# Offset convolution on four 64x64 tiles, own bank first, and its input made in two parts

### What is the reference?

```python
offsets = lax.conv_general_dilated(x, kernel, window_strides=(1, 1), padding='SAME', ...) + bias   # 3x3, 64 -> 128 channels
offs = jnp.transpose(offsets, (0, 3, 1, 2)).reshape(b * c, h, w, 2)
coords = offs + grid            # clipped to the image
frac = coords - floor(coords)
vals_t = vals_lt + (vals_rt - vals_lt) * frac[..., 0]
vals_b = vals_lb + (vals_rb - vals_lb) * frac[..., 0]
mapped = vals_t + (vals_b - vals_t) * frac[..., 1]
x = x + mapped
```

### What does the change do?

A convolution chunk is computed with 64x64 tiles in place of 128x128 and 64x128 ones: first each half of the rows of the array adds into its own bank, and after a wait for that each half adds into the other bank. It begins once both banks have been emptied. `conv_input` is called in two parts, with `shares` between them, and `reaches` stands one product and one weighing later in VectorE's order.

```diff
--- before.py
+++ after.py
@@ -667,6 +667,7 @@
         s_xc = sem("conv_input_ready")
         s_xd = sem("sample_input_ready")
         s_pl = sem("difference_rows_ready")
+        s_own = sem("conv_own_bank_done")
         s_cv = sem("conv_pair_done")
         s_off = sem("offsets_ready")
         s_u = sem("shifts_ready")
@@ -767,23 +768,38 @@
             pe.matmul(ps[:, 5, 0:B], avg[:], mvs[:, :, 1], start=True, stop=True)
             pe.matmul(ps[:, 6, 0:B], dif[:], mvs[:, :, 0], start=True, stop=True).then_inc(s_g, 1)
 
+            def go():
+
+                pe.sem_inc(s_go, 1)
+
+            def taps(m, q, k, x, row, e, start, stop):
+
+                half = slice(C * e, C * e + C)
+                y = 2 * RC * q + RC * k + (2 - e if row else 0)
+                for h in range(2):
+                    out = slice(C * h, C * h + C)
+                    mm = pe.matmul(ps[out, k, 0:LC], wc[half, 3 * row + x, out], xc[half, y:y + RC, x:x + W], start=start, stop=stop)
+                return mm
+
             def convolve(m, q, first=True, second=True):
 
-                banks = [ps[:, k, 0:LC] for k in range(2)]
+
                 if first:
-                    if q == 0:
-                        pe.wait_ge(s_xc, m + 1)
-                    for k in range(2):
-                        wait(pe, s_off, 2 * (CH * m + q) - 1 + k)
-                        y = 2 * RC * q + RC * k
+                    if q < 2:
+                        pe.wait_ge(s_xc, 2 * m + q + 1)
+                    wait(pe, s_off, 2 * (CH * m + q))
+                    go()
+                    for row in range(2):
                         for x in range(3):
-                            pe.matmul(banks[k], wc[:, x, :], xc[:, y:y + RC, x:x + W], start=(x == 0), stop=False)
+                            taps(m, q, 0, x, row, 0, row + x == 0, False)
+                            mm = taps(m, q, 1, x, row, 1, row + x == 0, False)
+                    mm.then_inc(s_own, 1)
                 if second:
+                    pe.wait_ge(s_own, CH * m + q + 1)
+                    go()
                     for x in range(3):
-                        for k in range(2):
-                            y = 2 * RC * q + RC * k + 2 - k
-                            half = slice(C * k, C * k + C)
-                            mm = pe.matmul(banks[k], wc[half, 3 + x, :], xc[half, y:y + RC, x:x + W], start=False, stop=(x == 2))
+                        taps(m, q, 0, x, 0, 1, False, x == 2)
+                        mm = taps(m, q, 1, x, 0, 0, False, x == 2)
                     mm.then_inc(s_cv, 1)
 
             def add(bank, sign, left, right, start, stop):
@@ -794,10 +810,6 @@
                     pe.matmul(ps[half, bank, 0:HC], sign[half, half], left[half], start=start, stop=stop)
                     mm = pe.matmul(ps[other, bank + 1, 0:HC], sign[half, half], right[half], start=start, stop=stop)
                 return mm
-
-            def go():
-
-                pe.sem_inc(s_go, 1)
 
             def row_sum(c, r, products, plus):
                 bank = 2 + 2 * ((5 * c + r) % 2)
@@ -875,12 +887,18 @@
             def scaled(dst, src, part):
                 return act.activation(dst, src, ACT.Identity, bias=aheadc[part, 1:2], scale=aheadc[part, 0:1])
 
-            def conv_input(m):
-                act.wait_ge(s_ah, 48 * (m + 1))
-                wait(act, s_cv, CH * m)
-                scaled(xc[:, 1:H, 1:1 + W], ahead[:, 1:H, 0:W], slice(0, P))
-                scaled(xc[0:C, H:H + 1, 1:1 + W], ahead[0:C, H:H + 1, 0:W], slice(0, C))
-                scaled(xc[C:P, 0:1, 1:1 + W], ahead[C:P, 0:1, 0:W], slice(C, P)).then_inc(s_xc, 1)
+            SPLIT = 2 * RC + 2
+
+            def conv_input(m, part):
+
+                if part == 0:
+                    act.wait_ge(s_ah, 48 * (m + 1))
+                    wait(act, s_cv, CH * m)
+                    scaled(xc[C:P, 0:1, 1:1 + W], ahead[C:P, 0:1, 0:W], slice(C, P))
+                    scaled(xc[:, 1:SPLIT, 1:1 + W], ahead[:, 1:SPLIT, 0:W], slice(0, P)).then_inc(s_xc, 1)
+                else:
+                    scaled(xc[:, SPLIT:H, 1:1 + W], ahead[:, SPLIT:H, 0:W], slice(0, P))
+                    scaled(xc[0:C, H:H + 1, 1:1 + W], ahead[0:C, H:H + 1, 0:W], slice(0, C)).then_inc(s_xc, 1)
 
             def sample_input(m, p):
                 wait(act, s_pl, 2 * (m - 1))
@@ -931,12 +949,14 @@
                 act.drain()
                 act.activation(w[:, :, 1:3, :], w[:, :, 1:3, :], ACT.Identity, bias=1.0, scale=-1.0).then_inc(s_wt, 1)
 
-            conv_input(0)
+            conv_input(0, 0)
+            conv_input(0, 1)
             sample_input(0, 0)
             for q in range(CH):
                 offsets(0, 0, q)
-            conv_input(1)
+            conv_input(1, 0)
             shares(0, 0, 0)
+            conv_input(1, 1)
 
             def body(i, first, last):
                 for p in range(2):
@@ -959,9 +979,11 @@
                         offsets(m + 1, 1 - p, 3)
                     middle(N + 3, p, 3)
                     if not last:
-                        conv_input(m + 2)
+                        conv_input(m + 2, 0)
                     if follows:
                         shares(m + 1, 1 - p, 0)
+                    if not last:
+                        conv_input(m + 2, 1)
 
             pairs(act, body)
 
@@ -1180,11 +1202,11 @@
                         products(m, p, c, 0)
                         if not (start and c == 0):
                             weigh(N4, before, 2)
-                        if c == 2:
-                            reaches(m, p)
                         products(m, p, c, 1)
                         if not (start and c == 0):
                             weigh(N4, before, 3)
+                        if c == 2:
+                            reaches(m, p)
                         products(m, p, c, 2)
                         if c == 1:
                             farthest(m, p)
```

### Where does the old version spend its time?

How to read it: one execution, slowest core, us unless ns; L and a number is a source line. 1 busy time by engine, 2 the same in 40 slices (tenths; PEclk the granted TensorE clock), 3 DMA queues, 4 the chain that set the end, 5 groups by cost and what they waited for, 6 DMA issues and landing times. The chain is left out here.

```text
span 6891.3 us, 227895 instructions
## 1 busy us (share of the span) xinstructions
PE 5686.4 (83%) x97635; PEld 3847.4 (56%) x97635; DVE 4953.8 (72%) x8502; ACT 3544.0 (51%) x5144; POOL 2664.2 (39%) x1572
## 2 busy tenths in 40 slices
PE   6888888888886899899989898987989868667666
PEld 5666666666664666666666666662555546333332
DVE  8888888888884777777777777778222245888887
ACT  5777777777775556655655566543322223111110
POOL 5766776676773112111211121110000000677777
PEclk9999999999998999999999999998999989666666
DMA  1101011011101322332223223317454455454543
GB/s 34 32 22 32 22 32 32 22 32 30 24 23 45 60 51 51 63 64 51 51 58 68 51 51 57 69 31 171 98 110 107 108 160 204 106 135 124 136 125 97
DMA packets 379977, 489.50 MB, mean 71 GB/s; under 512 B 295648, under 2 KB 331744, under 8 KB 360544
## 3 DMA queue, kind: packets, MB, share of 16 engines
q1 hardware_dynamic: 353376, 449.37, 27.9%
q0 software_dynamic: 25600, 25.74, 1.7%
HBM read 342.80 MB, written 132.11 MB: 69 GB/s over the span
## 5 line engine op out<-in xcount | busy, mean ns | idle before, releaser
L1868 POOL DMA_INDIRECT qu_code<-in_emb_t,qu_index x800 | 754.1, 943 | 1529.7 <-DVE qu_index L1994 1353.0
L1073 DVE TENSOR_TENSOR df_terms<-df_dxy,df_wt 128x1568 f32<-128x1568 f32 x512 | 1008.2, 1980 | 3.6
L455 POOL TENSOR_TENSOR at_shifted<-at_score,at_smax 128x1568 f32<-128x1568 f32 x256 | 722.0, 2820 | 623.3 <-DVE at_smax L533 620.5
L979 POOL TENSOR_TENSOR df_dy<-df_xd 128x600 f32<-128x600 f32 x64 | 139.5, 2180 | 2009.1 <-PE df_ps L795 1969.9
L300 PE MATMUL at_psR<-at_ident,at_prob 128*128 128x128 f32 x4096 | 582.4, 291 | 247.7 <-POOL at_prob L460 143.0
L460 POOL TENSOR_TENSOR at_prob<-at_prob,at_rsum 128x1568 f32<-128x1568 f32 x256 | 732.6, 2862 | 1.1 <-DVE at_rsum L541 1.1
L780 PE MATMUL df_ps<-df_xc,df_wc 128*128 128x392 f32 x1536 | 603.4, 547 | 129.8 <-ACT df_u L910 115.4
L794 PE MATMUL df_ps<-df_terms,df_minus 64*64 64x196 f32 x5120 | 562.0, 335 | 135.3 <-DVE df_rows L1082 134.7
L300 PEld LDWEIGHTS at_psR<-at_ident,at_prob 128*128 128x128 f32 x4096 | 473.3, 148 | 319.7 <-ACT at_on L397 125.2
L894 ACT ACTIVATE df_u<-df_ps,df_bc 64x84 f32<-64x84 f32 (+3 forms) x768 | 259.2, 337 | 740.8 <-PE df_ps L786 571.0
L1385 PE MATMUL br_ps<-br_a,br_w 32*32 32x392 f32 x18432 | 554.0, 511 | 50.4 <-issue 47.7
(11 more groups left out here) (261 smaller groups left out, 13136.6 us busy)
## 6 DMA issues: line engine op xcount, KB each, us to landing
qu_z<-z SPq DMA_DIRECT2D x64, 1568.0 KB, 6.5
df_ahead<-x SPq DMA_DIRECT2D x64, 826.0 KB, 15.7
df_raw<-x SPq DMA_DIRECT2D x64, 826.0 KB, 11.1
br_x<-x SPq DMA_DIRECT2D x128, 392.0 KB, 5.5
z<-br_z SPq DMA_DIRECT2D x256, 196.0 KB
x<-at_frame SPq DMA_DIRECT2D x16, 1740.5 KB
at_xtok<-in_x SPq DMA_DIRECT2D x32, 784.0 KB, 8.3
x<-df_x2o SPq DMA_DIRECT2D x64, 392.0 KB, 4.0
```

The costliest lines, as they stand in the source:

```text
L455: nc.gpsimd.tensor_tensor(shifted[:], score[:, n % 2], smax[:, n % 2].unsqueeze(2).to_broadcast([P, 32, TOK]), ALU.subtract).then_inc(s_su ...
L1073: dve.tensor_tensor(terms[:, (5 * c + j) % 4].rearrange("p t (y x) -> p t y x", x=W), taps, wt[:, c % 2, 1].rearrange("p t (y x) -> p t y ...
L1868: pool.indirect_dma_start(out=code[0:rows, p, n, :], out_offset=None, in_=A["emb_t"], in_offset=bass.IndirectOffsetOnAxis(ap=index[0:rows, ...
```

### How fast was the old version?

| | us |
|---|---|
| median of three runs (6879.19 to 6894.31) | 6881.14 |
| profiled execution, its own time | 6893.07 |
| its span | 6891.3 |
| TensorE matmul busy | 5686.4 (83%) |
| VectorE busy | 4953.8 (72%) |
| ScalarE busy | 3544.0 (51%) |
| GpSimd busy | 2664.2 (39%) |

### What was predicted before the run?

TensorE was taken to set the deformable stage's pace; 1.7 - 0.6 + 3.8 + 0.8 = 5.7 us per image, about 175 us over 31 images, less a little for pauses that move, gave 6728 us, range 6670 to 6805.

### What happened to the run time?

The edit hardly moved the run time (+0.29%).

| | before | changed |
|---|---|---|
| median of ten runs, us | 6887.41 | 6906.95 |
| ratio to before | | 1.0029 (1.0019 to 1.0039) |
| span of the profiled execution, us | 6891.3 | 6903.6 |
| mean time per image inside `deform`, us | 76.51 | 76.69 |
| first row sum of `deform` at, us | 2227.4 | 2237.7 |

The account below looks back on a forecast made before the run.

Parts of the forecast that it names:

- the tiles: Deformable stage's convolution: a chunk on 64x64 tiles takes 5.9 us instead of about 6.35; four chunks gain 1.7 us per image.
- the own-bank wait: Convolution: a pause only in the two chunks that run undivided, estimated 0.3 us each, 0.6 us back per image.
- The wait for both banks: Image boundary: the convolution after the 2.44 us pause must wait for both banks, not one, costing 1.4 us.
- VectorE's head start: Image boundary: second half of the convolution input put behind ScalarE's weights gives VectorE about 1.8 us, most spent again.
- image boundary: Between images: VectorE's 1.8 us mostly spent on the two-bank wait and slow first matmuls that stay; net gain 0.8 us.
- The moved reduction: VectorE's reduction, one product and weighing later: TensorE's 2.13 us pause and 1.7 us of lost clock go, together 3.8 us.
- The way to the other side: Deformable stage: bank pauses lower the clock, reduction's pause only moves; 3.6 us more per image, near 6995 us; slower 0.04.

### Why was the prediction wrong?

The prediction was 6728 us, a gain of about 150 us; measured was a loss of 0.3%, 6907 against 6887 us. The main cause is the convolution on 64x64 tiles. Put alone into the kernel before, it made it 120 us slower (7000 against 6880 us). With the old convolution and all the rest of the change kept, the kernel took 6774 us, 105 us less than before. The prediction's terms for the first (1.7 us gained by the tiles, 0.6 us back for the own-bank wait, 1.4 us for both banks) come to a loss of 0.3 us per image, and it is a loss of 3.67 us. Its terms for the second, 3.8 and 1.8 us, come to 5.6 us, and 3.1 us came.

- **The tiles (1.7 us gained, 0.6 us back for the own-bank wait): the step that failed.** The sum priced TensorE's columns and waits and put its instructions at nothing. The rate was read rightly. In a chunk that runs in two parts the matmuls take 4.15 and 2.2 us before and 3.95 and 2.0 us after, 0.4 us less, and the pause for the own bank measured 0.17 us. What the sum lacked is that a chunk now has 72 matmul records instead of 24, and that instructions have to come from memory too. The trace has them as DMA packets of 16,384 bytes, about 9 per image before and 10 to 11 after, and none for some 15 us while images are loaded. The changed kernel stood still in the second of the four chunks of convolution that run in an image's time, for 1.53 us per image, and in each of 26 images went on 1.3 to 1.7 us after the next packet had landed; what was slow around it brings it to 2.50 us. With the image loads cut to an eighth these 2.50 us went (74.19 against 76.69 us per image, 6809 us in all), while the same cut in the kernel before changed nothing (ratio 1.0009). The page "Runtime: NRT & Kernel Launch" of the Trainium skill, section "Instruction fetch mechanics", says that instructions are refilled in 16 KiB blocks by the sequencer's own DMA queue and that crossing a block is "mostly hidden". The size of the packets agrees; here the cost was not hidden, and the measurement decides.
- **The wait for both banks (1.4 us, set against VectorE's head start): right in length, wrong in place.** A convolution chunk may begin only when both of its banks are emptied. The prediction made this a part of an image boundary that comes out 0.8 us ahead, though 1.8 less 1.4 leaves 0.4. Alone in the kernel before, it cost 62 us, 1.89 us per image: the pause grew by 1.37 us, and with it the time at the low clock (half speed), from 6.17 to 8.27 us per image.
- **VectorE's head start from `conv_input` in two parts (1.8 us): at most 0.3 us with the old convolution.** ScalarE makes VectorE's weights before the second half of the convolution's input, so that VectorE can begin the next image sooner. With the old convolution its first product did begin 5.2 us ahead of the first row sum instead of 3.7 us, but it took 3.5 us instead of 2.1 us. What it waited for was not ScalarE alone: whenever a product begins while GpSimd computes its differences of the image, it ends 1.65 us after GpSimd's instruction, in all 182 cases in 26 images of the two kernels. So it ended no sooner, TensorE's wait for the first weighed row stayed at 1.28 us, the pause at the first chunk at 3.62 us (3.59 us before), and the later reduction explains 2.8 of the 3.11 us that this kernel gained per image. No run moved GpSimd's work alone. In the changed kernel the first product does end sooner, 4.0 us ahead of the first row sum instead of 1.6 us, and the wait of 1.28 us is gone.
- **The moved reduction (3.8 us): right in kind, too large.** VectorE's reduction of the largest offset was put one product and one weighing later. The pause of 2.14 us behind it went as forecast. The clock behind it was priced from one image, at 1.7 us; over 26 images it was 0.65 us, since the fall came in 10 of them. 2.8 us of the 3.8 us came.
- **The start of the stage.** The prediction had no term for it. The five convolution chunks ahead of the first image run one after another with the emptying of the banks, and the changed kernel needs 55.3 us from the first of them to the first row sum instead of 48.1 us.
- **The way to the other side** was named as pauses of the own bank and of both banks that let the clock fall, while the reduction's pause only moves. The both-bank part of it is what happened when that wait was put in alone. The own-bank pauses stayed at 0.17 us, the reduction's pause went, and the pause for instructions was on neither side of the account.

The parts of the changed convolution add up roughly. Both banks 1.89, instructions 2.50, own bank 0.35, and a pause at the edge of the loop 0.98 us per image make 5.7 us, against a loss of 3.67 us. The shorter matmuls give back 1.6 us, and the pause at the edge gives back 0.56 us, as the wait of 1.28 us for the first weighed row is gone in the images that have it; what remains is within 0.1 us. The pause at the loop's edge (2.0 us ahead of the first row sum of every second image, where the loop jumps back) is seen in every kernel with the changed convolution and in none with the old one. The same section of the Trainium skill says that a taken branch out of the fetched window forces a fetch that the engine waits for. A block of instructions does land 1.75 to 1.90 us before the pause ends, in all 13 of the 26 images that have it, and the shorter image load left this pause as it was; no run isolated it, and its cause stays open.

### What carries over to other kernels?

A rewrite that splits matmuls into smaller tiles is priced in instructions as well as in columns. Count the records per engine and look in the DMA view whether blocks of instructions come during every large load: where none comes for 15 us, as here, what has come before must last. Tiles that fill two banks in turn also need both banks at once, so a wait that had been half hidden behind the first bank comes out whole. And two changes made together should be read apart: here one call moved in VectorE's order brought most of 105 us, by the pauses in the trace, and the large rewrite beside it cost more than that. A head start for one engine is worth something only if the work it starts is not held up by what now runs beside it.

### What did the runs show of the hardware?

- Four 64x64 tiles of float32 with 392 columns run at 0.33 us per group, as the row sums' tiles had promised (12 groups, 48 records, in 3.95 us from their start to the next instruction's).
- Blocks of instructions come as DMA packets, and data traffic delays them. While data kept the DMA engines 92% busy no such packet came for 12 us; the first one behind the dry stretch set out at 33.3 us of an image with the whole image load, at 32.9 us with half of it and at 30.0 us with an eighth.
- A matmul stream that had run dry went on 1.53 us (1.33 to 1.69 us) after a block had landed.
- A product of VectorE (128x1568) that began while GpSimd computed a difference ended 1.65 us after that instruction of GpSimd, however early it began, and took up to 4.29 us; one that met none took 1.78 us.
- Such a pause has no releaser in the profile: it stands as "issue" inside a run of matmuls that wait for nothing.
- The granted clock fell to half for stretches of 3.4 or 6.8 us, in nearly every image at the pause of 2.4 us and more ahead of the first chunk, and in 10 of 26 images after the pause of 2.14 us. With the old convolution it stood there for 4.33 us per image with 5.4 us of pauses, 6.17 us with 7.5 us and 8.27 us with 8.9 us. In the changed kernel 8.9 us of pauses, spread over more and shorter ones, brought 6.04 us, so the total of the pauses alone does not set it.
